# Pos and neg masks for two steps at once, with four steps of sign buffer, in a graph attention layer on eight cores

### What does this kernel compute?

```python
h = jnp.einsum('ni,hif->hnf', x, W)                 # N = 6144, 512 -> 8 heads x 64
s1 = jnp.einsum('hnf,hf->hn', h, a1)
s2 = jnp.einsum('hnf,hf->hn', h, a2)
scores = leaky_relu(s1[:, :, None] + s2[:, None, :], negative_slope=0.2)
scores = jnp.where(adj[None] > 0, scores, -9e15)
att = softmax(scores, axis=-1)
out = elu(concat_heads(jnp.einsum('hnm,hmf->hnf', att, h)))
y = layernorm(x + out)
```

### What does the change do?

The pos mask of two steps is made by one instruction, and the neg mask of the same two follows right behind it, ahead of the pair's other VectorE work. A second buffer of two steps of signs lies in the place of the weights `w_hl`, which are free once the last tile of h is done; pairs of steps take the two buffers in turn. ScalarE's signs run four steps ahead instead of two, VectorE's two steps ahead instead of one, and the signs of steps 6 and 7 stand ahead of the copies of units 2 and 3 in ScalarE's order. The gather of a head moves from the fourth to the fifth step of the next.

```diff
+            more_sign = w_hl[:].rearrange("p l k c -> p (l k c)")[:, 0:SIGNS * G * R // 2].bitcast(i8).rearrange(...)
+            def sign_of(s):
+                return (sign if s < RING + SIGNS or s // UPS % 2 == 0 else more_sign)[:, s % SIGNS]
-            GATHER_AT = 3
+            GATHER_AT = 4
+            def sign_free(s):
+                return s - SIGNS + 1 if s < RING + SIGNS else max(s // UPS - 1, RING // UPS) * UPS
...
             # POOL
-                        pool.wait_ge(pos_ready, (h + 1) * GROUPS + GATHER_AT + 1)
+                        pool.wait_ge(masks_ready, (h + 1) * GROUPS + GATHER_AT + 2)
...
             # ACT
-                        act.wait_ge(pos_ready, s - SIGNS + 1)
+                        act.wait_ge(pos_ready, sign_free(s))
+                    if s == RING + SIGNS:
+                        act.wait_ge(h_done, MT)
...
-                for u in range(1, RING // UPS + U_AHEAD):
+                high_pos(1)
+                for s in range(RING + SIGNS, RING + SIGNS + UPS):
+                    signs(s)
+                for u in range(2, RING // UPS + U_AHEAD):
                     high_pos(u)
                 for s in range(RING, STEPS):
                     u = s // UPS + U_AHEAD
                     if s % UPS == UPS - 1 and u < UNITS:
                         high_pos(u)
-                    if s + SIGNS < STEPS:
-                        signs(s + SIGNS)
+                    if s + SIGNS + UPS < STEPS:
+                        signs(s + SIGNS + UPS)
...
             # DVE
+                def pos_masks(s):
+                    two, g = slice(s % RING, s % RING + UPS), s % GROUPS
+                    signs_of = sign if s // UPS % 2 == 0 else more_sign
+                    if s < GROUPS:
+                        dve.wait_ge(near_ready, (s + UPS) * G)
+                    dve.wait_ge(masks_used, s + UPS - RING)
+                    dve.wait_ge(sign_dve, s + UPS)
+                    dve.wait_ge(sign_act, s + UPS)
+                    nc.vector.scalar_tensor_tensor(out=pos[:, two]..., in0=signs_of[:]..., scalar=POS * EACH_BYTE,
+                                                   in1=near[:, g * G:(g + UPS) * G, :]...,
+                                                   op0=ALU.bitwise_xor, op1=ALU.bitwise_and).then_inc(pos_ready, UPS)
...
                 signs(RING)
+                signs(RING + 1)
                 low_pos(1)
                 join(2)
                 weigh_pos(2)
...
-                    pos_mask(s)
+                    if s % UPS == 0:
+                        pos_masks(s)
+                        neg_masks(s + UPS - 1)
                     if h >= 1 and g == GATHER_AT:
                         gather(h - 1)
...
                     if made and s % UPS == 0 and not is_spilled(u):
                         join(u)
-                    if s + 1 < STEPS:
-                        signs(s + 1)
+                    if s + UPS < STEPS:
+                        signs(s + UPS)
                     if made and s % UPS == 0:
                         weigh_pos(u)
-                    if s % UPS == UPS - 1:
-                        neg_masks(s)
```

More of the change, by code:

```diff
@@ L140, in build @@
             total = work[:, J * PAIR:].rearrange("p (s j f) -> p s j f", s=2, j=J)
+            more_sign = w_hl[:].rearrange("p l k c -> p (l k c)")[:, 0:SIGNS * G * R // 2].bitcast(i8).rearrange("p (s t n) -> p s t n", s=SIGNS, t=G)
+            def sign_of(s):
+                return (sign if s < RING + SIGNS or s // UPS % 2 == 0 else more_sign)[:, s % SIGNS]
             def adj_in(m):
@@ L441, in sign_tile @@
                     h, g = divmod(s, GROUPS)
-                    last = nc.scalar.activation(sign[:, s % SIGNS, t, :], s1_b[:, h % 2, :], ACT.Sign,
+                    last = nc.scalar.activation(sign_of(s)[:, t, :], s1_b[:, h % 2, :], ACT.Sign,
                                                 bias=s2p[:, 0, g * G + t, h:h + 1])
@@ L579, in signs @@
                     if s >= SIGNS:
-                        dve.wait_ge(pos_ready, s - SIGNS + 1)
+                        dve.wait_ge(pos_ready, sign_free(s))
+                    if s == RING + SIGNS:
+                        dve.wait_ge(h_done, MT)
                     if not dve_tiles(s):
@@ L585, in signs @@
                     for t in range(dve_tiles(s)):
-                        last = nc.vector.tensor_scalar(sign[:, s % SIGNS, t, :].bitcast(u8), s1_b[:, h % 2, :],
+                        last = nc.vector.tensor_scalar(sign_of(s)[:, t, :].bitcast(u8), s1_b[:, h % 2, :],
                                                        s2p[:, 1, g * G + t, h:h + 1], float(BOTH), ALU.is_lt, ALU.mult)
@@ L603, in pos_mask @@
                     dve.wait_ge(sign_act, s + 1)
-                    nc.vector.scalar_tensor_tensor(out=words(pos, s % RING), in0=words(sign, s % SIGNS), scalar=POS * EACH_BYTE,
+                    nc.vector.scalar_tensor_tensor(out=words(pos, s % RING), in0=sign_of(s).rearrange("p t n -> p (t n)").bitcast(u32), scalar=POS * EACH_BYTE,
                                                    in1=near_words(s), op0=ALU.bitwise_xor,
                                                    op1=ALU.bitwise_and).then_inc(pos_ready, 1)
+                def pos_masks(s):
[6 more added lines that the diff above has]
+                    dve.wait_ge(sign_act, s + UPS)
+                    nc.vector.scalar_tensor_tensor(out=pos[:, two].rearrange("p r t n -> p (r t n)").bitcast(u32),
+                                                   in0=signs_of[:].rearrange("p r t n -> p (r t n)").bitcast(u32), scalar=POS * EACH_BYTE,
+                                                   in1=near[:, g * G:(g + UPS) * G, :].rearrange("p t n -> p (t n)").bitcast(u32),
+                                                   op0=ALU.bitwise_xor, op1=ALU.bitwise_and).then_inc(pos_ready, UPS)
                 def neg_mask(s):
```

### Where does the old version spend its time?

One profiled execution on the slowest core, in us unless ns is written; L12 is line 12 of the kernel. 1 busy time (PEld: TensorE's weight loads), 2 busy tenths in 40 slices (PEclk: granted clock), 3 DMA queues, 4 the chain that ended last, 5 costly groups with the idle time before them and its releaser, 6 DMA issues. The chain is left out here.

```text
span 447.4 us, 13435 instructions; the slowest of 8 cores (442.7 to 447.4 us)
## 1 busy us (share of the span) xinstructions
PE 404.0 (90%) x5570; PEld 329.4 (74%) x5570; DVE 416.3 (93%) x718; ACT 349.0 (78%) x522; POOL 26.1 (6%) x33
## 2 busy tenths in 40 slices
PE   3679989999999988999999999999999999999920
PEld 1234444444444488999999999999999999999920
DVE  3669999989998899999999999999999999999993
ACT  4125454577787549999999999999999999999721
POOL 0000000000000000001011011011001002003000
PEclk9799999999999999999999999999999999999975
DMA  6667999988996353302262202302202202100012
GB/s 175 224 190 230 283 290 309 298 294 277 304 341 208 109 132 73 63 6 46 62 142 52 60 3 49 63 1 51 61 4 49 62 1 51 27 3 2 3 71 74
DMA packets 47969, 53.04 MB, mean 119 GB/s; under 512 B 33008, under 2 KB 33056, under 8 KB 47904
## 3 DMA queue, kind: packets, MB, share of 16 engines
q1 hardware_dynamic: 47904, 52.13, 40.4%
HBM read 44.14 MB, written 7.99 MB: 117 GB/s over the span
## 5 line engine op out<-in xcount | busy, mean ns | idle before, releaser
L442 ACT ACTIVATE sign<-s_b,s2p 128x768 int8<-128x768 f32 x294 | 250.0, 921 | 5.4 <-DVE pos L605 5.3
L962 PE MATMUL psum<-ring,pos 128*128 128x130 f16 x2304 | 162.9, 219 | 7.9 <-DVE neg L618 4.8
L962 PE MATMUL psum<-vn,neg 128*128 128x130 f16 x2304 | 161.8, 220 | 0.0
L928 PE MATMUL psum<-w_hl,ring 128*128 128x512 f16 x576 | 135.3, 387 | 13.5 <-DVE ring L535 11.9
L962 PEld LDWEIGHTS psum<-ring,pos 128*128 128x128 fp8e4 x2304 | 138.9, 97 | 10.5 <-issue 9.6
L962 PEld LDWEIGHTS psum<-vn,neg 128*128 128x128 fp8e4 x2304 | 138.2, 98 | 0.0
L928 PEld LDWEIGHTS psum<-w_hl,ring 128*128 128x128 f16 x576 | 53.9, 99 | 75.1 <-ACT ring L404 12.4
L605 DVE SCALAR_TENSOR_TENSOR pos<-sign,near 128x768 uint32<-128x768 uint32 x96 | 91.0, 948 | 0.7 <-ACT sign L442 0.7
L424 ACT ACTIVATE vn<-big 128x520 f16<-128x520 f32 x48 | 31.0, 647 | 37.7 <-DVE big L568 37.6
L586 DVE TENSOR_SCALAR sign<-s_b,s2p 128x768 uint8<-128x768 f32 x90 | 55.4, 615 | 0.0
L618 DVE TENSOR_SCALAR neg<-pos 128x1536 uint32<-128x1536 uint32 x46 | 43.7, 949 | 0.1
(11 more groups left out here) (76 smaller groups left out, 161.1 us busy)
## 6 DMA issues: line engine op xcount, KB each, us to landing
vn<-in_x_c SPq DMA_DIRECT2D x24, 512.0 KB, 6.4
work<-in_adj_t SPq DMA_DIRECT2D x20, 384.0 KB, 6.5
adj_more<-in_adj_t SPq DMA_DIRECT2D x18, 384.0 KB, 7.3
weighed_rows<-big SPq DMA_DIRECT2D x24, 260.0 KB, 6.3
big<-weighed_rows SPq DMA_DIRECT2D x24, 260.0 KB, 4.0
s_b<-in_adj_t SPq DMA_DIRECT2D x10, 384.0 KB, 6.7
s_b<-s_rows SPq DMA_DIRECT2D x8, 384.0 KB, 4.3
vn<-in_x_own SPq DMA_DIRECT2D x6, 256.0 KB, 5.7
```

Source lines behind the costliest of these rows:

```text
L442: last = nc.scalar.activation(sign[:, s % SIGNS, t, :], s1_b[:, h % 2, :], ACT.Sign, bias=s2p[:, 0, g * G + t, h:h + 1])
L928: last = nc.tensor.matmul(psum[:, h_bank(m), :], x_hl[:, m % XS, xh, k, :], w_hl[:, wh, k, :], start=k == 0 and n == 0, stop=k == KT - 1 a ...
L962: last = nc.tensor.matmul(acc_of(h, j, side), mask[:, s % RING, t, j * P:(j + 1) * P].bitcast(f8), values, start=first and j == rows[0], s ...
```

### How long did it take before?

| what | value |
|---|---|
| time, median of 3 runs | 448.07 us (447.74 to 449.49) |
| the profiled execution's own time | 449.19 us |
| its span on the slowest core | 447.4 us |
| busy over the span: PE, DVE, ACT, POOL | 404.0, 416.3, 349.0, 26.1 us |
| busy from 300 to 350 us: PE, DVE, ACT | 49.33, 49.93, 49.21 us |
| pos mask, 128x768 words, DVE | 96 times, 948 ns |
| neg mask, 128x1536 words, DVE | 46 times, 949 ns |
| sign tile 128x768, ACT | 294 times, 921 ns |
| sign tile 128x768, DVE | 90 times, 615 ns |
| weigh and low half, 128x520, DVE | 48 times each, 689 ns |
| high half, 128x520, ACT | 48 times, 636 ns |
| matmul with a mask, 128x130, PE | 4608 times, 219 and 220 ns from start to modelled end |

### Did it help?

Slower: a run takes 4.4% more time than it did.

The changed kernel takes 467.7 us (median of 5 runs, 466.65 to 469.75), against 448.07 (447.74 to 449.49). The ratio is 1.044, with a 95% interval of 1.042 to 1.046: 19.6 us slower, where no change was forecast.

The account below looks back on a forecast made before the run. VectorE was taken to bound the attention stage; +2.0 (neg wait) + 2.8 (start) - 2.5 (TensorE's end) - 0.7 (sign wait) = +1.6 us, 449.6. Forecast: no change, leaning slower; alternatives 452.1 and near 445, no range stated.

Parts of the forecast that it names:

- VectorE sets the pace: Attention stage, 300 to 350 us: VectorE busy 49.93 us; one head's work repeats every 33.7 us, TensorE needs about 32.9.
- The neg mask's wait: Neg directly behind the double pos mask: 1.79 us against 2 x 0.87, about +2 us over forty pairs.
- The start: Loop's start: six ScalarE sign tiles between its first two copies move the first mask from 164.22 to 167.0, +2.8 us.
- TensorE's end 2.5 us earlier: Last head: a pair's masks, finished ahead of its other VectorE work, reach TensorE earlier; its end comes 2.5 us earlier.
- TensorE gaining nothing: Strongest way to clearly slower: the gather pair still binds TensorE's end despite earlier masks, giving 452.1 us; no chance given.
- ScalarE's freedom worth little: Attention stage: extra freedom for ScalarE's signs is worth little, as ScalarE needs 33.0 us per head against VectorE's 33.7.
- One wait of 0.7 us: A wait for signs that the change was to remove, -0.7 us.

### Why was the prediction wrong?

The main cause of the 19.6 us is the order of VectorE's operations, not the double mask. The change put the second sign tile of a pair right ahead of the pos mask that reads it, and the neg mask right behind the pos mask that it reads, on the engine that sets the pace. Moving the sign away alone brought the changed kernel from 467.7 to 457.1 us; moving the neg away alone, to 459.1; undoing the new order at the loop's start alone, to 464.9; all three, to 445.55, 2.7 us below the kernel before. The forecast was no clear change, +1.6 us (its terms add up to 449.7, where it wrote 449.6). Three of its steps failed: it left a term out, sized another too small, and counted a gain that was not there.

- **VectorE sets the pace: right.** It was busy 49.93 of 50 us before. With its waits and stops taken out one at a time, what the trace shows lost there came off the end nearly whole: 10.6 of 11.6 us ahead of pos, 8.6 of 8.7 ahead of neg, 2.8 of 2.7 at the start.
- **The neg mask's wait: right in kind, mis-sized.** A double pos mask lasts 1.76 us, as forecast (1.75). But the forecast took 1.79 us from the start of a double pos mask to that of neg, from one short dependent pair (a 390-element join and a small copy) that started 0.04 us after the end ahead of it. Measured over 46 pairs it is 1.87, with a gap of 0.11. Against two single masks (2 x 0.87) that is 0.13 us more per pair, 6.1 us in all, where 0.05 us and, over forty pairs, 2 us were forecast.
- **The sign ahead of the pos mask: missed, and it is the largest term.** The forecast listed the new order of a pair but looked for a dependent neighbour only between pos and neg. The pair is a loop: its last operation is the sign tile of the odd step, and the first of the next pair is the pos mask that reads that sign. From sign to pos it takes 0.82 us, and from a sign to an independent operation 0.53: 38 places x 0.292 = 11.1 us. In the kernel before, weighing and low half, or a neg mask, stood between. Moving one sign of each pair right ahead of its mask in the old kernel, at 45 places, cost 8.3 us.
- **The start: right.** 2.8 us were forecast for the six sign tiles that ScalarE now makes ahead of two copies; the first mask came 2.7 us later, and undoing the order gave 2.8 us back.
- **TensorE's end 2.5 us earlier: wrong.** The forecast took the masks of a pair, finished earlier within the pair, as a gain at the end. A pair with a join took VectorE 5.9 us and one with a gather 7.7, against 5.47 of TensorE. So TensorE waited for the masks of each of the last three pairs (1.90, 0.31 and 1.80 us), and its end lies as far behind VectorE's last neg mask as before: 427.5 - 419.0 = 8.5 us before, 448.3 - 439.8 = 8.5 us after, and 8.5 us also with the three orders mended. The forecast named this as its alternative, TensorE gaining nothing, and came to 452.1 with it, still 15.6 us short. The last neg mask and the last matmuls, before the change and after it:

```profile
418.03 0.96 DVE L618 TENSOR_SCALAR neg<-pos 128x1536 uint32<-128x1536 uint32 x1
426.64 0.84 PE L962 MATMUL psum<-vn,neg 128*128 128x130 f16 x12
...
438.88 0.96 DVE L648 TENSOR_SCALAR neg<-pos 128x1536 uint32<-128x1536 uint32 x1
439.99 0.84 PE L993 MATMUL psum<-ring,pos 128*128 128x130 f16 x12 [1.80 <-DVE neg L648]
...
447.50 0.84 PE L993 MATMUL psum<-vn,neg 128*128 128x130 f16 x12
```

- **ScalarE's freedom worth little: right.** One wait of 0.7 us went; with the orders mended, double masks and freedom together gave 2.7 us.

The account closes on the trace. From the first pos mask of the loop to the end of the last neg mask VectorE took 418.99 - 164.22 = 254.8 us before and 439.84 - 168.07 = 271.8 us after, 17.0 more. Sign to pos gives 11.1, pos to neg 6.1, the wait for signs -0.7, and a small copy ahead of pos, which reads nothing of it, 7 x 0.07 = 0.5 (0.18 us from its start to that of pos instead of 0.11; why is open): 17.0. With 2.7 at the start that is 19.7, beside the 19.6 measured. (The spans of the two traces differ by 20.5 us, 1.1 of it from the first stage.)

That a dependent neighbour starts late can be read from the trace alone. Among masks, signs, joins, weighings and low halves an operation that waits for nothing starts 0.08 us before the recorded end of the one ahead, and one that waits for the operation right ahead of it 0.09 to 0.21 us after that end; a small copy behind the operation it reads started 0.03 us after it. The Trainium skill, page Perfetto Trace Analysis, section Per-engine timelines, describes this: the next VectorE instruction may begin to fetch its data before the one ahead has its writes acknowledged, which is the recorded end, while a semaphore is seen only after that. The trace agrees. The page VectorE: DVE Perf Modes of the Trainium skill, section The DRAIN you can't avoid, states that a semaphore after each operation of a chain cost nothing extra in a measurement of copies, and in its section Rules for kernel authors that operations, not semaphores, are to be made fewer. Where an operation waits for its direct neighbour, the measurement here decides otherwise: 46 fewer operations saved 0.07 us each (1.67 us from a double mask to an independent operation, against 2 x 0.87), and each wait for the direct neighbour cost 0.19 us (pos to neg) or 0.29 us (sign to pos).

### What carries over to other kernels?

When an engine is busy all the time, write out its order as a loop, the seam from the last operation back to the first included, and look at each neighbour that reads what the one ahead wrote: each such place among the masks cost 0.2 to 0.3 us here, more than merging two instructions saved (0.07 us). Put an independent operation between: that took the gap away at both places here. And if a wait of the same 0.2 us is put down now to one engine, now to another, move its neighbour before believing that either engine is late.

### What did the runs show of the hardware?

The gap behind a dependency is not one number. Between a VectorE sign and the pos mask that waits for it and for two other semaphores it was 0.21 us, 0.14 with only the order of two waits swapped (467.7 to 464.9 us), and 0.09 ahead of a single mask in the old kernel, whose waits stand in the order that gave 0.21. Ahead of neg, with one wait, it was 0.11. What sets the difference between single and double masks was not tried and stays open.

TensorE stood idle for 3.24 us ahead of its fifth step (to 170.99 us in the changed kernel's trace). Shortly after, three groups of twelve matmuls started 1.0 to 1.3 us apart instead of 0.68, at the lower of its two clock levels (1.2 instead of 2.4 GHz); the granted clock over 170 to 180 us was 0.83, and 1.00 in every later stretch up to 440 us. VectorE paced the kernel there, and giving back the idle time at the start moved the end by 2.8 us, VectorE's own stop, and no more. In two other traces the lower clock did reach VectorE, once in each: with the neg mask moved away from the pos mask (granted clock 0.73 over 170 to 180 us) the third double pos mask waited 1.22 us, until TensorE had finished its sixth step and so freed the slots, and with only two waits swapped (0.76) it waited 0.90 us.
